# Products of zeros on TensorE in the first three slots and between the two stages of a vision block

### Which function is being tuned?

```python
h = tok(x, w, b)                                   # (64, 196, 768) @ (768, 128) + b
h = h + attention(layernorm(h), edges, q, k, v, o) # softmax(q k^T / 4 + col_bias) v, then o
x2 = layernorm(h)
gate = softmax(relu(x2 @ gw1 + gb1) @ gw2 + gb2)   # top 2 of 8, weights by a second softmax
h = h + sum_e combine[:, e] * (gelu(x2 @ we1[e] + be1[e]) @ we2[e] + be2[e])
```

### What does the change do?

A function issues a number of products of `filler`, a tile in SBUF that GpSimd sets to zero at the start; the stationary part has 128 columns and the moving part 256. The result goes to a PSUM bank (PV) whose content nobody needs at that time. The function is called at seven places: eight products before the first embedding (with a wait for the memset of the tile), three after the second half of the first embedding, five at the end of slot 1, two before and three after the transposes of the edge bias in slot 2, and seven before and eight after `chunk_turn`, which stands between the stages.

```diff
+            def keep_busy(times):
+
+                for _ in range(times):
+                    mm(ps[:, PV, 0:TO], filler[:, 0:P], filler[:, 0:TO], start=True, stop=True)
+
             def edge_sums():
...
                 last_.then_inc(bias_T, 1)
+                keep_busy(3)
                 pe.wait_ge(bias_done, 3)
...
                 if t == 0:
+                    pe.wait_ge(memsets, 3)
+                    keep_busy(8)
                     pe.wait_ge(c_embed, 48)
                     embed(i0, 0)
...
                     if s == 2 and t == 2:
+                        keep_busy(2)
                         edge_turn()
...
                     if s == 1 and i0.live:
                         embed(i0, 1)
+                        if t == 0:
+                            keep_busy(3)
...
                     if s == 7 and t == 0:
                         edge_sums()
+                    if s == 7 and t == 1:
+                        keep_busy(5)
...
+            keep_busy(7)
             chunk_turn()
+            keep_busy(8)
             pe.wait_ge(w2_in, 32 * NPAIR)
             turn_x(0)
```

### What did one profiled run look like?

The page is one execution under the profiler, slowest core; times in us unless marked ns, Lnnn a source line. Parts: engine busy times, 40 slices in busy tenths (PEclk is TensorE's granted clock), DMA queues, the critical chain, the costliest instruction groups (busy, mean ns, idle before and its releaser), DMA issues.

```text
span 1114.2 us, 36273 instructions
## 1 busy us (share of the span) xinstructions
PE 1065.6 (96%) x11667; PEld 891.4 (80%) x11667; DVE 828.3 (74%) x3443; ACT 695.7 (62%) x1846; POOL 491.5 (44%) x909
## 2 busy tenths in 40 slices
PE   5799999999999999999999999999983999999997
PEld 5577788787877878878787787887752999999997
DVE  4457888888888888888888888888854666666665
ACT  1146666666666666666666666666642666666665
POOL 2113444454444444445444444444442444544444
PEclk8689999999999999999999999999965999999999
DMA  8211222232232233222112212211003788878884
GB/s 252 71 45 45 81 96 89 93 126 88 88 124 96 88 107 113 88 78 84 60 61 85 64 60 77 72 60 39 24 23 110 216 234 231 235 212 232 245 226 127
DMA packets 69784, 126.62 MB, mean 114 GB/s; under 512 B 12122, under 2 KB 36357, under 8 KB 69600
## 3 DMA queue, kind: packets, MB, share of 16 engines
q1 hardware_dynamic: 40992, 71.30, 21.2%
q10 hardware_dynamic: 18400, 33.29, 10.8%
q0 software_dynamic: 10208, 19.71, 5.4%
HBM read 100.71 MB, written 25.10 MB: 113 GB/s over the span
## 4 chain that ended last, share of the span: by engine, by line
PE 71%; DVE 17%; issue 5%; DVEq 4%; DMA 2%; POOL 1%; ACT 0%; POOLq 0%; SPq 0%; ACTq 0%
PE ps L948 19%; PE ps L908 11%; PE ps L922 9%; PE ps L1010 4%; DVE patches L852 4%; PE ps L1074 4%; DVE patches L855 4%; DVE patches L864 3%; PE ps L1034 3%; DVE patches L861 3%; PE ps L1016 3%; PE ps L988 2%; PE ps L1030 2%; DVEq L848 2%; PE ps L1069 2%
## 5 line engine op out<-in xcount | busy, mean ns | idle before, releaser
L780 DVE TENSOR_REDUCE rowmax<-ps 98x4 f32<-98x784 f32 x256 | 248.9, 972 | 105.5 <-PE ps L948 105.3
L537 ACT ACTIVATE room<-ps 98x784 f32<-98x784 f32 x256 | 210.8, 823 | 122.5 <-PE ps L955 115.6
L948 PE MATMUL ps<-kside,qside 18*98 18x196 f32 x2048 | 237.5, 350 | 1.8 <-DVE kside L662 1.4
L955 PE MATMUL ps<-qside,kside 18*98 18x196 f32 x2048 | 234.0, 346 | 0.3 <-ACT room L537 0.3
L420 POOL DMA_INDIRECT xsort<-room,pos_i x128 | 128.6, 1005 | 197.6 <-DVE room L702 170.4
L564 ACT ACTIVATE room<-ps,room 128x128 f32<-128x128 f32 x500 | 142.5, 368 | 85.1 <-PE ps L1099 84.3
L948 PEld LDWEIGHTS ps<-kside,qside 18*98 18x98 f32 x2048 | 151.7, 162 | 40.6 <-issue 27.7
L446 POOL DMA_INDIRECT h_out<-patches,room x125 | 122.1, 977 | 139.3 <-DVE patches L864 134.1
L908 PE MATMUL ps<-patches,wtok_s 128*128 128x196 f32 x768 | 156.5, 342 | 9.1 <-DMA ident<-consts_in 8.6
L955 PEld LDWEIGHTS ps<-qside,kside 18*98 18x98 f32 x2048 | 149.7, 160 | 1.4 <-ACT room L537 1.0
L1110 PE MATMUL ps<-w_s,room 128*128 x1000 | 138.7, 282 | 1.2 <-ACT room L564 0.8
(11 more groups left out here) (153 smaller groups left out, 1932.3 us busy)
## 6 DMA issues: line engine op xcount, KB each, us to landing
patches<-x_in SPq DMA_DIRECT2D x64, 588.0 KB, 3.8
room<-wexp_in ACTq DMA_DIRECT2D x125, 258.0 KB
room<-xsort SPq DMA_DIRECT2D x125, 130.0 KB
w_s<-w_in SPq DMA_DIRECT2D x28, 256.0 KB, 4.0
b_s<-b_in SPq DMA_DIRECT2D x28, 128.0 KB, 4.0
xsort<-room,pos_i POOLq DMA_INDIRECT x128, 3.1
h_out<-patches,room POOLq DMA_INDIRECT x125, 3.6
xsort<-filler SPq DMA_DIRECT2D x1, 1950.0 KB, 10.3
```

The source lines that it names most:

```text
L537: nc.scalar.activation(probs[:, h:h + 2].rearrange("p h c n -> p h (c n)"), ps[0:HALF, S2:S2 + 2, 0:2 * N], ACT.Exp, scale=float(HD) ** -0 ...
L780: v.tensor_reduce(rowmax[:, img.ring2].rearrange("p c h f -> p h c f")[:, 2 * p:2 * p + 2, :, ROW_MAX], ps[0:HALF, S1:S1 + 2, 0:2 * N].rea ...
L948: last_ = mm(ps[0:HALF, S1 + j, c * N:(c + 1) * N], qside[part, rows_.ring, g, half], kside[part, rows_.ring, g, :], start=True, stop=True)
L955: last_ = mm(ps[0:HALF, S2 + j, c * N:(c + 1) * N], kside[part, turned_.ring, g, half], qside[part, turned_.ring, g, :], start=True, stop= ...
```

### What were the times without the change?

| what | value |
| --- | --- |
| median of three runs | 1114.21 us |
| the profiled execution | 1115.97 us, span of the trace 1114.2 us |
| PE (TensorE matmul) busy | 1065.6 us, 96% of the span |
| DVE (VectorE) busy | 828.3 us, 74% |
| ACT (ScalarE) busy | 695.7 us, 62% |
| POOL (GpSimd) busy | 491.5 us, 44% |
| chain that ended last, by engine | PE 71%, DVE 17%, issue 5% |
| mean granted clock of TensorE | 0.961 of full |

### Did it help?

New time over old: 0.9915, so faster.

The changed kernel takes 1102.03 us, the median of eight runs (1100.67 to 1109.84). Eight runs of the kernel before, the three of the start among them, have a median of 1114.45 us (1104.61 to 1115.82). The ratio is 0.9915 with a 95% interval of 0.9886 to 0.9943, so between 6 and 13 us are gained.

A forecast was written before the change was run, and what follows sets the result against it. Where the change acts, the prediction took TensorE to be idle or busy at half clock. It added 4.5 us from slots 2 and 3 and 2.5 us between the stages, together 7 us, giving 1107.2 us, range 1102.0 to 1112.2.

The forecast's parts named there:

- The price of the half clock: Slots 2 and 3: earlier full clock would gain up to 5.1 us for one slot, some 4 for the other, 9 in all.
- I expect it to fall again inside these slots and count half: Slots 2 and 3: score products on 18 rows would not hold full clock, so 4.5 of 9 us is gained.
- one idle stretch, around 30 us: Ahead of the half-clock stretch from about 34 us: the clock fell after this stretch, PE busy 1.86 of 5 us.
- The cost of the products: At all added products: 0.96 us each at half clock, 0.48 at full, nearly all fitting into idle time.
- The rival of the prediction: Ahead of bias and second stage: zero products do not hold the clock, delay both 1 to 2 us, 1117 us; slower 0.08.
- The 2.5 us between the stages: From 857 to 863 us: full clock saves about 3 us, less what ScalarE's GELU holds back, leaving 2.5 us.
- the 4.5 us of the first slots: Slots 2 and 3: half of the 9 us that earlier full clock could give, counted as 4.5 us.

### Why was the prediction right in direction and too small?

**The main cause.** Ten products of zeros in the waits of slots 1 and 2 keep TensorE at full clock through slots 2 and 3, where before the granted clock fell to 0.50. With all 36 products the granted clock read 1.00 in every window from 30 to 70 us. With these ten alone eight instructions of the scores took 0.91 us and not 1.63. The transposes of the normalised rows, a mark that each image passes once in the first stage, started at 53.95 us for the fourth image against 65.05 us before, and the kernel took 1103.78 us against 1108.86 us of the kernel before in the same set of runs (ratio 0.9938, interval 0.9911 to 0.9965). With all 36 products the ratio is 0.9915 (0.9886 to 0.9943).

**The price of the half clock was nearly right.** The prediction put it at up to 5.1 us for slot 3 and some 4 us for slot 2, 9 in all; the traces show 11.42. From the third image's transposes to the fourth's the changed kernel takes 9.40 us and the kernel before 15.38 us, 5.98 us less; the prediction had taken 10.28 us, the time of the next and fuller slot, for that step at full clock. The step before shrinks from 17.53 to 12.09 us, 5.44 us less. With 0.96 us gained ahead of it that makes a lead of 12.38 us.

**The step that failed: "I expect it to fall again inside these slots and count half".** It did not fall. In the trace of the kernel before, work made up of score products on 18 rows and ordinary products had not lifted the clock in 25 us, and the prediction took from this that it could not hold it either. The changed kernel ran them at full clock, eight instructions in 0.91 us and not 1.63, with the granted clock at 1.00 all through, although TensorE was idle for up to 0.7 us of every 5. In two other traces the clock even came back during the same work, at about 48 us, some 10 to 14 us after the fall.

**Which waits brought the clock down.** The prediction named one idle stretch, around 30 us, and read TensorE as busy without a break from 34 us on. The trace shows three waits: 3.29 us for the normalised rows and 1.00 and 1.43 us around the edge bias, and no break only from 36.9 us on. With only the first filled the clock fell at about 38 us and came back at 48; with only the other two filled it fell at about 33 us and came back at about 37. Each of these is one trace; only with all three filled did it stay up.

The clock also came back while TensorE was kept busy mostly by products whose operands are all zeros: with the five around the bias alone, and the four transpose instructions between them, the granted clock rose from 0.50 to 1.00 at about 37 us, and the scores behind took 0.91 us where 1.63 us stood before.

**The cost of the products was right.** By the estimate one takes 0.48 us at full clock and 0.96 at half. Five took 2.32 us at full clock, 0.46 us each, and with the five around the edge bias alone two took 1.91 us at half clock. They ran inside waits: the wait for the normalised rows shrank from 3.29 to 1.14 us, and the work behind it was not late: the transposes start 4.45 us after the start of the embedding's six instructions ahead of them (26.73 and 31.18 us), as before (27.69 and 32.14 us). The rival of the prediction, that products of zeros do not hold the clock and only delay what follows, to 1117 us, did not come about.

**The 2.5 us between the stages was mis-sized.** It was to come from a second stage that starts at full clock. The products there do bring the clock up, but they end at 846.9 us and the first gathered tile comes at 849.6; in the changed kernel's trace the clock fell again in that wait, at about 849 us, and the first matmuls of the second stage took 1.91 us, as before. With these 15 products alone the clock was still full when the first tile came, 2.61 us after the products, and fell 2.2 us later, so the next matmuls took 1.76 and 1.91 us. From the start of the plan's last instruction on VectorE to the second group of outputs the two traces with these products take 14.5 us and the six without 15.2 us (14.74 to 15.72): 0.7 us, of which 0.4 lie in the transposes of the plan, done 0.58 us after that start in the changed kernel and 1.00 before. With these 15 alone the ratio was 1.0012 (0.9978 to 1.0046). The prediction had set the length of the eight products, 3.8 to 7.7 us, against a wait of 6.77 us and had not asked what the remainder does to the clock.

**The total is partly luck.** The forecast of 1107.2 us had a range down to 1102.0 us, and the median is 1102.03. Of the two terms of the gain of 7 us, the 4.5 us of the first slots was too small and the 2.5 us between the stages too large. And the size depends on the runs of the kernel before, which fall into two heaps: the ten products' 1103.78 us is 3.8 us below the median of the lower heap (1107.6 us) and 11.6 us below that of the upper (1115.4 us). Beside the changed kernel six of the eight runs of before were of the upper heap, in the larger set 11 of 31.

**What the prediction did not see: one trace is one draw.** The kernel before takes 1105 to 1110 us in some executions and 1114 to 1117 us in others. The trace that the prediction read was of the upper heap, with the clock back at 64.4 us; in the kernel with products between the stages alone, whose first slots are those of the kernel before, it came back at 48.5 us and the fourth image stood at 58.60 us. So part of the gain is that the late return no longer happens; no trace of a run of the lower heap was kept, so that these all have an earlier return is not shown. Where the clock falls in the drain, in which the last images leave the first stage and to which the change adds no product, goes with up to 8.5 us more or less: it fell 745 us after the fourth image in the changed kernel's traced execution (1109.84 us) and 762 us after it with the first slots' products alone (1101.34 us). That the other seven runs of the changed kernel, at 1100.67 to 1102.6 us with a mean clock of 0.981 to 0.984, have the later fall is what their times and clocks suggest; they have no trace, and why the fall comes early or late stays open. Of the three kernels with the products of slots 1 and 2, the two that have those of slot 0 beside them had runs of 1109 to 1110 us (4 of 18), and the one without had none in ten; that the products of slot 0 cause them is not shown.

### What carries over to other kernels?

Where TensorE is busy without a break at half clock, look for the waits ahead of it, and try a few products of zeros there. Here the five at the end of slot 1 took 2.32 us in a wait of 3.29 us and delayed nothing, and with the five around the bias they kept the stretch behind at full clock, its scores at 0.91 us and not 1.63. The clock stayed up only with all the waits in a row bridged, up to the moment when real work followed: with one half of the ten alone it fell at about 38 us, with the other at about 33 us. The products between the stages, which ended 2.6 to 2.7 us before the data, gave nothing that the medians show. And where a kernel's times fall into heaps, compare several executions by marks along the trace before one of them is read as the rule.

### What did the runs show of the hardware that was not expected?

The record of the granted clock reads 1.00 from the start of each trace until its first recorded change, although the durations show TensorE at half clock for part of that time: with the products of slot 0 their first 16 instructions took 5.39 to 5.83 us, where ten take 2.32 us at full clock, and without them the twelve of the first embedding took 4.29 us and not 2.26, both under a recorded 1.00. With only the ten products of slots 1 and 2, the windows up to 815 us all read 1.00. That kernel's timeline of PE:

```profile
22.52 0.57 PE L1008 MATMUL ps<-ident,xn 98*128 98x98 f32 x2
22.89 2.21 PE L914 MATMUL ps<-patches,wtok_s 128*128 128x196 f32 x6
...
28.00 1.16 PE L914 MATMUL ps<-patches,wtok_s 128*128 128x196 f32 x6
```

The same six instructions take 2.21 us at 22.89 us and 1.16 us at 28.00 us under the same 1.00; the kernel before shows 2.22 us for them at a recorded 0.50. So TensorE started at half clock here and was at full clock by 28 us, and the durations tell what the record does not. The mean clock of the whole execution counts that stretch as full clock: it reads 0.984 here, and the 34 us recorded at 0.50, from 815.6 to 849.8 us, account for all that is missing. The eight products at the start do speed up the first embedding, to those 2.26 us. But what follows waits for other engines: with the products of slot 0 alone TensorE waits 2.82 us for the normalised rows of the first image, a wait that the kernel before does not have, and the fourth image came only 0.95 us sooner, at 64.10 us.
